# Expert weights split into high and low parts during attention and kept in DRAM

### What does this kernel compute?

```python
# attention layer: x (4, 1024, 256), 16 heads of 16, causal, keys and values through a latent of 64
x = x + layernorm(attention(layernorm(x), W_dq, W_uq, W_dkv, W_uk, W_uv, W_o))
# expert layer on y = layernorm(x): 8 experts, each token takes its 2 best
def ffn(x, Wg, gamma, beta, W1, b1, W2, b2):      # W1 (8, 256, 1024), W2 (8, 1024, 256)
    w, idx = top_k(xf @ Wg, 2); w = softmax(w)
    normed = xhat[None] * gamma[:, None] + beta[:, None]
    h = relu(einsum('end,edf->enf', normed, W1) + b1[:, None])
    out = einsum('enf,efd->end', h, W2) + b2[:, None] + xf[None]
    return einsum('ne,end->nd', cw, out)          # cw: w at the chosen experts, else 0
x = x + layernorm(ffn(layernorm(x), ...))
```

### Which lines change?

A new DRAM tensor `ws` holds the high and the low part of both weight matrices of all 8 experts. In each of the 16 attention groups SyncE loads one raw matrix (1 MB), GpSimd makes both parts ahead of step 8 of the group, in halves of the width, and SyncE stores both (2 MB) and fetches the next. The splits in routing and in the expert stage go; in their place GpSimd issues loads of both parts from `ws`, 4 MB for an expert, and TensorE waits for those loads.

```diff
 NSL = NG
+E, F = 8, 1024
+HALF_W = C * F // P
+assert B * NG == 2 * E
...
+        raw = s.sb("raw", [P, HALF_W])
+        raw_hi = s.sb("raw_hi", [P, HALF_W], F32R)
...
+                def fetch_raw(expert, which):
+                    if which == 0:
+                        sp.dma_start(raw[:].rearrange("p (k f) -> p k f", k=CT),
+                                     d["w1"][bass.ds(expert, 1)].rearrange("o (k p) f -> (o p) k f", p=P)).then_inc(raw_in, 16)
+                    else:
+                        sp.dma_start(raw[:].rearrange("p (k c) -> p k c", c=C),
+                                     d["w2"][bass.ds(expert, 1)].rearrange("o (k p) c -> (o p) k c", p=P)).then_inc(raw_in, 16)
+                def keep_split(b, g):
+                    sp.wait_ge(split_lo, at(b, g, 2, 2))
+                    halves = d["ws"][bass.ds(b * (NG // 2) + g // 2, 1), g % 2]
+                    sp.dma_start(halves[0, 0], raw_hi[:].bitcast(F32)).then_inc(split_out, 16)
+                    sp.dma_start(halves[0, 1], raw[:]).then_inc(split_out, 16)
+                    sp.wait_ge(split_out, at(b, g, 32, 32))
+                    if ahead(b, g, 1):
+                        fetch_raw(b * (NG // 2) + (g + 1) // 2, (g + 1) % 2)
+                fetch_raw(0, 0)
                 max_rows(0, 0, first.index(("turn", 0, 0)))
                 sp.wait_ge(started, 2)
@@ -529,6 +554,7 @@
                             load_group(sp, d, slots, b, g + 3)
                         if ahead(b, g, 1):
                             max_rows(g + 1, b, turn_job(steps))
+                        keep_split(b, g)
                         sp.dma_start
...
+                def split(b, g):
+                    pool.wait_ge(raw_in, at(b, g, 16, 16))
+                    for n in range(2):
+                        part = slice(n * HALF_W // 2, (n + 1) * HALF_W // 2)
+                        pool.tensor_copy(raw_hi[:, part], raw[:, part]).then_inc(split_hi, 1)
+                    for n in range(2):
+                        part = slice(n * HALF_W // 2, (n + 1) * HALF_W // 2)
+                        pool.wait_ge(split_hi, at(b, g, 2, n + 1))
+                        pool.tensor_tensor(raw[:, part].bitcast(F32R), raw[:, part], raw_hi[:, part], ALU.subtract
+                                           ).then_inc(split_lo, 1)
                 for b in range(B):
                     steps, after = numbered(b)
                     for g in range(NG):
                         for k, step in enumerate(steps[g]):
+                            if k == TB:
+                                split(b, g)
                             for what, n in step:
                                 if what[0] == "out":
                                     divide(b, g, what[2], n)
...
-                sp.dma_start(raw1[:], d["w1"][0].rearrange("(k p) f -> p k f", p=P)).then_inc(w0_in, 16)
-                sp.dma_start(raw2[:], d["w2"][0].rearrange("(k p) c -> p k c", p=P)).then_inc(w0_in, 16)
...
+                for which, w in enumerate((w1, w2)):
+                    for part in range(2):
+                        pool.dma_start(w[part][:].bitcast(F32).rearrange("p k f -> p (k f)"), d["ws"][0, which, part]
+                                       ).then_inc(keep["w_in0"], 16)
...
-                dve.wait_ge(w0_hi, 2)
-                dve.tensor_tensor(w1[1][:], raw1[:], w1[0][:], ALU.subtract).then_inc(w0_lo, 1)
-                dve.tensor_tensor(w2[1][:], raw2[:], w2[0][:], ALU.subtract).then_inc(w0_lo, 1)
-                dve.wait_ge(w0_lo, 2)
...
-                act.wait_ge(w0_in, 32)
-                act.activation(w1[0][:], raw1[:], ACT.Copy).then_inc(w0_hi, 1)
-                act.activation(w2[0][:], raw2[:], ACT.Copy).then_inc(w0_hi, 1)
...
                 def fill(q, r):
-                    pool.dma_start(raw1[:], d["w1"][bass.ds(q * 2 + r, 1)].rearrange("o (k p) f -> (o p) k f", p=P)
-                                   ).then_inc(raw_in, 16)
-                    pool.dma_start(raw2[:], d["w2"][bass.ds(q * 2 + r, 1)].rearrange("o (k p) c -> (o p) k c", p=P)
-                                   ).then_inc(raw_in, 16)
                     pool.wait_ge(w_used, q * 2 + r + 1)
                     pool.wait_ge(b_used, q * 2 + r + 1)
+                    for which, w in enumerate((w1[r], w2[r])):
+                        for part in range(2):
+                            pool.dma_start(w[part][:].bitcast(F32).rearrange("p k f -> p (k f)"),
+                                           d["ws"][bass.ds(q * 2 + r, 1), which, part].rearrange("o p f -> (o p) f")
+                                           ).then_inc(w_in[r], 16)
                     biases(q, r)
-                    pool.wait_ge(raw_in, q * 64 + r * 32)
-                    settle(pool, keep["passed"])
-                    pool.tensor_copy(w1[r][0][:], raw1[:]).then_inc(bv, 1)
-                    pool.tensor_copy(w2[r][0][:], raw2[:]).then_inc(bv, 1)
-                    pool.wait_ge(bv, q * 4 + r * 2)
-                    pool.tensor_tensor(w1[r][1][:], raw1[:], w1[r][0][:], ALU.subtract).then_inc(w_made, 1)
-                    pool.tensor_tensor(w2[r][1][:], raw2[:], w2[r][0][:], ALU.subtract).then_inc(w_made, 1)
-                    pool.wait_ge(w_made, q * 4 + r * 2 + 2)
-                pool.nop().then_inc(w_made, 2)
                 biases(0, 0)
...
-                    pe.wait_ge(w_made, q * 4 + r * 2 + 2)
+                    pe.wait_ge(w_in[r], q * 64 + 64)
...
+    d["ws"] = nc.dram_tensor("ws", (E, 2, 2, P, HALF_W), F32, kind=SCRATCH).ap()
```

More of the change, by code:

```diff
@@ L469, in attend @@
         bank_read = [s.sem(f"bank_read{i}") for i in range(NBK)]
+        raw_in, split_hi, split_lo, split_out = (s.sem(n) for n in ("raw_in", "split_hi", "split_lo", "split_out"))
         pm_done, nh_hi, nh_done = (s.sem(n) for n in ("pm_done", "nh_hi", "nh_done"))
@@ L816, in _ @@
                 body(B - 1)
-E, K, F = 8, 2, 1024
+K = 2
 FT = F // P
@@ L837, in route @@
         gb = keep["gb"]
-        raw1, raw2, w1, w2 = keep["raw1"], keep["raw2"], keep["w1_0"], keep["w2_0"]
+        w1, w2 = keep["w1_0"], keep["w2_0"]
         xh = s.sb("xh", [P, TILES, C])
@@ L903, in route @@
             s.sem(n) for n in ("exp_done", "scattered", "picked", "owned", "xf_kept", "root_done"))
-        w0_in, w0_hi, w0_lo = s.sem("w0_in"), s.sem("w0_hi"), s.sem("w0_lo")
         counting, counted, pad_known, padded, rows_known = (
@@ L1228, in experts @@
         ident, base, gb = keep["ident"], keep["base"], keep["gb"]
-        raw1, raw2 = keep["raw1"], keep["raw2"]
         w1 = [keep["w1_0"], [s.sb(f"w1{p}", [P, CT, F], F32R) for p in "hl"]]
@@ L1245, in experts @@
         NHB = len(ps_h)
-        raw_in, raw_used, w_made, w_used = s.sem("raw_in"), s.sem("raw_used"), s.sem("w_made"), s.sem("w_used")
+        w_in, w_used = [keep["w_in0"], s.sem("w_in1")], s.sem("w_used")
         b_in = [s.sem(f"b_in{r}") for r in range(2)]
@@ L1251, in experts @@
                                "up_done", "out_made", "o_done", "stored"))
-        bv, b_used = s.sem("bv"), s.sem("b_used")
+        b_used = s.sem("b_used")
         pieces = ((0, 0), (0, 1), (1, 0))
@@ L1582, in build @@
             w = Store(nc, inner, "weights")
-            keep["raw1"], keep["raw2"] = w.sb("raw1", [P, CT, F]), w.sb("raw2", [P, FT, C])
+            keep["w_in0"] = w.sem("in0")
             keep["w1_0"] = [w.sb(f"w1_0{p}", [P, CT, F], F32R) for p in "hl"]
```

### What does the profiler show before the change?

One profiled execution on the slowest core, in us unless ns is written; L12 is line 12 of the kernel. 1 busy time (PEld: TensorE's weight loads), 2 busy tenths in 40 slices (PEclk: granted clock), 3 DMA queues, 4 the chain that ended last, 5 costly groups with the idle time before them and its releaser, 6 DMA issues. The chain is left out here.

```text
span 1575.1 us, 26764 instructions
## 1 busy us (share of the span) xinstructions
PE 1122.4 (71%) x8321; PEld 786.8 (50%) x8322; DVE 880.2 (56%) x2078; ACT 647.8 (41%) x1114; POOL 509.2 (32%) x490
## 2 busy tenths in 40 slices
PE   6835688888888888888814505978979979899000
PEld 3412344434443434444214405977979979899000
DVE  5514556655665666556058535666575675655245
ACT  3520155545554555555635422533433434344322
POOL 3100033323332333333446774033031230300785
PEclk9975578877887988778855556999989999899555
DMA  5964213221322132201111243121221212111324
GB/s 161 300 180 127 73 48 98 71 75 50 98 69 75 59 99 68 78 35 45 35 55 44 78 144 124 60 90 44 92 90 43 92 40 91 37 46 40 90 80 156
DMA packets 94507, 133.15 MB, mean 85 GB/s; under 512 B 26372, under 2 KB 68756, under 8 KB 94356
## 3 DMA queue, kind: packets, MB, share of 16 engines
q1 hardware_dynamic: 82696, 95.51, 19.7%
q0 software_dynamic: 11744, 36.74, 7.3%
HBM read 75.82 MB, written 55.87 MB: 84 GB/s over the span
## 5 line engine op out<-in xcount | busy, mean ns | idle before, releaser
L742 ACT ACTIVATE att_pt<-att_ps_s 128x1024 f32<-128x1024 f32 (+3 forms) x384 | 294.8, 812 | 269.8 <-PE att_ps_s L660 268.4
L772 DVE TENSOR_REDUCE att_pm<-att_ps_m 128x1 f32<-128x512 f32 (+1 forms) x512 | 306.6, 651 | 176.7 <-PE att_ps_m L612 104.5
L1409 ACT ACTIVATE moe_hf<-moe_ps_h,moe_b 128x256 f32<-128x256 f32 x288 | 136.9, 475 | 295.3 <-PE moe_ps_h L1360 241.4
L612 PE MATMUL att_ps_m<-att_k,att_q 50*128 50x512 f32 (+3 forms) x576 | 178.3, 449 | 20.8 <-DVE att_pm L772 10.7
L570 POOL TENSOR_SCALAR_AFFINE_SELECT att_pt<-att_pt 128x512 f32<-128x512 f32 x128 | 80.5, 635 | 325.1 <-ACT att_pt L742 325.1
L1435 DVE TENSOR_TENSOR moe_hTl<-moe_hf,moe_hTh 128x256 fp32r<-128x256 f32 x288 | 163.3, 567 | 9.9
L660 PE MATMUL att_ps_s<-att_q,att_k 50*128 50x512 f32 (+3 forms) x576 | 141.0, 451 | 31.8 <-ACT att_pt L742 30.9
L677 PE MATMUL att_ps_o<-att_pt,att_v 128*17 128x512 f32 (+3 forms) x1152 | 142.8, 618 | 10.1 <-POOL att_pt L570 6.2
L560 POOL TENSOR_TENSOR att_rec<-att_sums,att_minus 128x16 f32<-128x16 f32 x33 | 95.8, 2903 | 140.3 <-ACT att_sums L728 140.3
L1433 DVE CAST moe_hTh<-moe_hf 128x256 fp32r<-128x256 f32 x288 | 119.9, 416 | 33.7 <-ACT moe_hf L1409 33.6
L612 PEld LDWEIGHTS att_ps_m<-att_k,att_q 50*128 50x128 f32 x576 | 92.9, 217 | 66.2 <-DVE att_pm L772 49.9
(11 more groups left out here) (199 smaller groups left out, 2570.5 us busy)
## 6 DMA issues: line engine op xcount, KB each, us to landing
weights_raw<-in_w POOLq DMA_DIRECT2D x14, 1024.0 KB, 7.3
ys<-att_zeros SPq DMA_DIRECT2D x16, 640.0 KB, 3.7
moe_rows<-xs SPq DMA_DIRECT2D x38, 256.0 KB, 2.7
ys<-moe_o SPq DMA_DIRECT2D x36, 256.0 KB, 2.2
att_q<-qs SPq DMA_DIRECT2D x48, 128.0 KB
att_k<-ks SPq DMA_DIRECT2D x48, 128.0 KB
vs<-proj_v SPq DMA_DIRECT2D x32, 136.0 KB, 7.7
proj_x<-in_x POOLq DMA_DIRECT2D x8, 512.0 KB, 6.6
```

The source lines that it names most:

```text
L612: last[e] = pe.matmul(ps_m[(n + e) % NBK][:, at_col:end], qg[slot][rows, h // 2, i * P:(i + 1) * P], kg[slot][rows, h // 2, k0:k0 + keys], ...
L742: act.activation(pt[:, blk % NPT, 2 * p:2 * p + 2, off:CH], ps_s[k % 2][:, :, off:CH], ACT.Exp, scale=HS ** -0.5).then_inc(ex_done, 1)
L772: return dve.tensor_reduce(pm[:, g % 2, place, h:h + 1], src, AX.X, ALU.max)
L1409: act.activation(hf[:, f % NHB], ps_h[f % NHB][:], ACT.Relu, bias=b1[r][:, f:f + 1]).then_inc(hf_done, 1)
```

### How long did it take before?

| | before |
|---|---|
| time, median of 3 runs | 1578.49 us (1576.39 to 1583.69) |
| the profiled execution | 1577.51 us, its span 1575.1 us |
| busy share of the span | PE 71%, DVE 56%, PE weight load 50%, ACT 41%, POOL 32% |
| attention, 65 to 790 us | PE busy 585.10, DVE 385.75, ACT 338.44, POOL 193.35 us; clock 0.78; DMA 81 GB/s |
| routing, 790 to 951 us | PE 47.24, DVE 92.16, ACT 56.58, POOL 103.43 us |
| experts, 951 to 1455 us | PE 442.85, DVE 318.69, ACT 197.43, POOL 111.12 us; clock 0.93; DMA 69 GB/s |
| combination, 1455 to 1575 us | POOL 80.67, DVE 49.86 us |

### What happened to the run time?

Run time went down by 3.2%.

| | before | after |
|---|---|---|
| time, median | 1577.44 us (4 runs, 1573.77 to 1583.69) | 1525.45 us (4 runs, 1524.09 to 1529.61) |
| ratio | 1 | 0.9678, 95% interval 0.9645 to 0.9711 |
| span of the profiled execution | 1575.1 us | 1522.4 us |
| projections, up to the first attention instruction of GpSimd | 133.7 | 136.5 |
| attention, from there to GpSimd's first instruction of routing | 665.1 | 666.8 |

The change saves 52 us. The expert stage alone gives 55.4 us; routing gives 1.7 us; attention and projections take 4.4 us of it back in this pair of executions. Of the 19 runs of the kernel before that stand beside the experiments, one was slow, 1696.66 us at a granted clock of 0.649 where the others took 1564.14 to 1586.43 us at 0.787 to 0.802, and the ratios leave it out.

What follows compares the result with a forecast made beforehand. The prediction took TensorE to set the expert stage's pace, broken by waits due to GpSimd's weight split. Its terms summed as 1578.5 - 41 - 3 - 2 + 4 = 1536.5 us, predicted as 1536 us, range 1522 to 1558 us.

Steps and rivals of the forecast that it cites:

- TensorE's waits: Expert stage: TensorE's 8 waits for the low part of the hidden tile go, 41 us off.
- The clock after the waits: Expert stage: fewer matmuls follow a long idle time at a lower clock, about 3 us off.
- Routing: Routing stage: VectorE loses two subtractions of the first expert's weights that stretched two scatters, 2 us off.
- The attention part: Attention: small VectorE instructions from SBUF perhaps held once per group, and 3 MB more DMA per group, 4 us added.
- the fit into idle time: Attention: 6.5 us of split per head group fits where GpSimd idles for 8.08 us ahead of the next division.
- The loads of both parts: Expert stage: loads double to 4 MB per expert but have the other expert's whole time, nothing counted.
- The way to a slower kernel: Attention: split holds VectorE's maxima, TensorE waits 6.5 us in 16 groups, 104 us against 46 saved, 1636 us; slower 0.06.

### Why was the prediction right, and which term was too small?

The main cause of the measured 52 us is that GpSimd's long weight-splitting instructions no longer run beside VectorE in the expert stage. There each VectorE instruction whose operands all lie in SBUF had lasted until the GpSimd instruction beside it ended, up to 4.79 us instead of 0.43, and TensorE ran out of hidden tiles. With the four instructions per expert put back on spare buffers in the kernel after the change, where the weights are ready as early as ever, the time rose to 1586.0 us, and TensorE waited 42.2 us again. With the old kernel's split merely cut into pieces of 256 columns, in place, the time fell to 1529.8 us (0.9674 of before, against 0.9678 for the change), and the waits to 4.5 us.

- **TensorE's waits, forecast at 41 us: right.** The waits for the hidden tile's low part were 41.2 us and are gone. Reading this one row as gain was sound, as no other wait took its place: ScalarE's and VectorE's waits for TensorE are of an engine that is not the limit.
- **The clock after the waits, forecast at 3 us: this is the step that was mis-sized; it is 14 us.** The same matmuls took 443.93 us before and 429.68 after. The profile before had it to read: behind a wait of 7.66 us the granted clock was 0.50 (1.2 GHz) for about 3 us, and the 14 steps from the first matmul's start at 1043.88 to the fifteenth's at 1047.04 took 3.2 us, where full speed steps each 0.117 us, 1.6 us in all. One such wait so costs about 1.5 us more than itself, and 8 of them 12 us as an estimate. Read behind every one of the eight waits, the time lost at the lower clock adds up to 14.0 us. The forecast took a small allowance in place of this sum, and that is the main reason why the time, 1525.45 us, lies 10.5 us under the forecast of 1536, though inside the range of 1522 to 1558.
- **Routing, 2 us: right.** Without VectorE's two subtractions beside GpSimd's scatters, the stage's chain of scatters ended 2.0 us sooner (145.5 to 143.5 us).
- **The attention part, 4 us: the size borne out within its uncertainty, the fit into idle time not everywhere.** Added alone to the old kernel it cost 6 us (2 to 11); taken out of the new one it gave 4 us, with overlapping intervals. The forecast said that the split fits into GpSimd's idle time, read off one group with 8.08 us idle. That holds in half of the 16 groups only: the idle time was 5.6 to 8.2 us, in 8 groups less than the 6.7 us of work. It did no harm that the profile shows, since no engine is shown waiting for the division behind it. The maxima that VectorE takes from PSUM were not held: the longest was 693 ns before and after, beside subtractions of 2.37 us. The small combination of maxima in SBUF was, 0.16 us before and up to 1.3 us after, once per group. One cost was not forecast: in the profiled execution after the change TensorE waited 9.7 us in 3 waits for the transfer of row maxima, before it had none, and with the attention part added alone it was 0.8 us. How the 4 to 6 us divide between the holds, these waits, the 1 MB load and 2 MB of stores per group, and the clock wasn't separated.
- **The loads of both parts, nothing: right.** 4 MB per expert landed within some 12 us, and TensorE never waited for them.
- **The way to a slower kernel, 1636 us, did not come:** it needed the maxima from PSUM to be held, and they were not (693 ns at most, before and after).

The Trainium skill, page "SBUF — State Buffer", section "Who interferes with whom", says that VectorE and GpSimd share one pair of SBUF ports. By the same section of the Trainium skill, where VectorE runs in a mode that takes both of its port pairs, as a cast can, or has two inputs in SBUF while GpSimd reads SBUF, the side that comes second blocks fully for the other's whole instruction, while a reduction never contends on this chip. This case agrees on both: a cast took 4.62 us and the two-input subtraction behind it 4.60 us beside GpSimd subtractions of 4.59 and 4.53 us, and maxima from PSUM stayed at 693 ns or less.

The page "TensorE: Matmul & The Clock Gate" of the Trainium skill, section "What's actually happening", gives 1.2 GHz for the idle array and 2.4 GHz once it has been busy. The trace agrees: 0.50 of full speed behind the 7.66 us wait, and 0.99 in the 3 us that follow.

### What carries over to other kernels?

Before moving GpSimd work out of a stage, look at the length of its single instructions: where they run beside a VectorE chain that feeds TensorE, cutting them to about the length of VectorE's own instructions brought 45 of the 55 us here, with no extra DRAM tensor and no work in another stage. When work is moved, put it beside VectorE instructions that read PSUM: here neither the maxima (one operand, in PSUM) nor the additions of a product in PSUM to a bias in SBUF were held. Put it into idle time of GpSimd that a timeline shows, and read that time in every group and not in one. And price a wait of TensorE with what follows it: read the clock behind one such wait, and add the lost part for each.

### What was not expected of the hardware?

The narrow pieces take GpSimd more time, by more than half: 16 casts of 256 columns took 7.96 us against 3.9 us for two of 2048, and 16 subtractions 12.39 us against 9.1 us. Only part of that is the turns: where VectorE had nothing to run beside it, a narrow cast took 0.39 us, beside VectorE's casts and subtractions 0.50 us, and an eighth of a long one is 0.24 us. VectorE paid far less: its casts took 0.48 us beside GpSimd's narrow casts and 0.82 us beside its narrow subtractions, instead of 0.29, the two engines going in turns. A fill of 20.4 us with a turn for VectorE each 0.5 to 0.8 us cost TensorE about 1.4 us (4.5 us of waits and 5.6 us more of busy time over 7 fills), and one of 13 us with 3 to 5 turns cost it about 6 us of waiting and 2 us at the lower clock (41.2 and 14.25 us over 7 fills).
